# Batch 0's hs turned by SBUF transfers and VectorE's block transpose, in one Mamba-2 layer

### What is the reference?

```python
gate, hBC, dt = jnp.split(hidden_states @ in_proj_w.T, [INTER, INTER + CONV_DIM], axis=-1)
hBC = silu(causal_conv(hBC, conv_w) + conv_b)
hs, Bx, Cx = jnp.split(hBC, [INTER, INTER + G * N], axis=-1)
X = (hs * dt[..., None])                      # needed with tokens as the contracted axis
Y_diag = jnp.einsum('bclsh,bcshp->bclhp', M, X)
states = jnp.einsum('bclhn,bclhp->bchpn', B_decay, X)
y = (Y_diag + Y_off).reshape(b, L, H, P) + D_res   # D_res = D * hs, not transposed
xg = y.reshape(b, L, INTER) * silu(gate)
out = x + rms_norm_by_group(xg) * norm_weight @ out_proj_w.T + ffn(xn)
```

### What was edited?

Only batch 0 changes its way. Its raw conv goes into a buffer of its own, `hs_pre`; the silu writes it into `hs` with the columns in the order (square, chunk, token in square). Four SBUF-to-SBUF transfers (`spread`) put its 128x512 values where one block transpose of VectorE (32x32 blocks, `square_hs`) gives the turned tile in `xd`, which is then scaled by dt in place. The skip works in the new column order, and the gating brings it back into token order while it writes over the gate, from where the tile is stored. On ScalarE the silu of batch 0 comes ahead of the split of the weights' high parts. On GpSimd the gating comes ahead of the decay, the second growth scaling waits for the first mix, the low parts for the second. The spreads stand between the two growth transfers of a round. Batch 1 is turned by TensorE as before.

```diff
 SQ = 32
+SQS = CH // SQ
...
             hs = sb("hs", [P, 2, BATCH, SEQ])
-            gate = sb("gate", [P, 2, BATCH, SEQ])
+            hs_pre = sb("hs_pre", [P, SEQ])
+            hs_rows = sb("hs_rows", [P, P // SQ, NC * SQ])
             two = ExitStack()
...
             hs_bank, gate_bank = bank[:, 0:2], bank[:, 2:4]
-            names = ("tap0", "taps", "hs_ready", "gate_ready", "filled", "hs_turned", "xd_ready", "xw_ready",
+            names = ("tap0", "taps", "hs_ready", "gate_ready", "filled", "xd_ready", "xw_ready",
                      "drops0", "drops1", "exp_done", "m_ready", "states_full", "prev0", "prev_steps", "grown", "y_full",
...
+            in_order = lambda a: a.rearrange("p (c j s) -> p c j s", j=SQS, s=SQ)
+            by_square = lambda a: a.rearrange("p (j c s) -> p c j s", j=SQS, s=SQ)
+            by_block = lambda a: a.rearrange("p (j x) -> p j x", j=SQS)
+
+            def hs_raw(par_t, b):
+
+                return hs[:, par_t, b] if b else hs_pre[:]
+
             def conv(dve, t, q, b):
...
                 dve.wait_ge(s["tap0"], at("tap0", u))
-                taps_rest(dve, hs[:, q % 2, b], hs_bank[:, b], par_of(t), s["taps"], at("taps", u - 1))
+                taps_rest(dve, hs_raw(q % 2, b), hs_bank[:, b], par_of(t), s["taps"], at("taps", u - 1))
...
                 act.wait_ge(s["taps"], at("taps", u))
-                act.activation(hs[:, par_t, b], hs[:, par_t, b], ACT.Silu).then_inc(s["hs_ready"], 1)
+                if b:
+                    act.activation(hs[:, par_t, b], hs[:, par_t, b], ACT.Silu).then_inc(s["hs_ready"], 1)
+                else:
+                    after(act, "skip_added", u - 4)
+                    act.activation(by_square(hs[:, par_t, b]), in_order(hs_pre[:]), ACT.Silu).then_inc(s["hs_ready"], 1)
...
                 sb, _ = alloc(three)
+                gate = sb("gate", [P, 2, BATCH, SEQ])
                 xd = sb("xd", [P, BATCH, NC, P])
...
                 grow_loaded = [sem(f"grow_loaded{b}") for b in range(BATCH)]
-                y_bank = [bank[:, 4 + b].rearrange("p (c l) -> p c l", l=CH) for b in range(BATCH)]
+                y_bank = [by_square(bank[:, 4]), bank[:, 5].rearrange("p (c l) -> p c l", l=CH)]
+                hs_spread, hs0_turned, hs1_turned = sem("hs_spread"), sem("hs0_turned"), sem("hs1_turned")
                 turn_bank = [bank[:, 6 + b].rearrange("p (c l) -> p c l", l=CH) for b in range(BATCH)]
...
                         sp.wait_ge(s["gated"], at("gated", t * 2 + b))
-                        sp.dma_start(gated_dram[t, :, bass.ts(b, SEQ)], yg[:, b]).then_inc(gated_stored[b], 16)
-
+                        sp.dma_start(gated_dram[t, :, bass.ts(b, SEQ)], yg[:, b] if b else gate[:, t % 2, b]).then_inc(gated_stored[b], 16)
+
+                    def spread(t):
+
+                        after(sp, "hs_ready", 2 * t)
+                        if t:
+                            sp.wait_ge(hs0_turned, t)
+                        for j in range(SQS):
+                            sp.dma_start(hs_rows[bass.ts(j, SQ)], hs[:, t % 2, 0, bass.ts(j, NC * SQ)]).then_inc(hs_spread, 16)
+
+                    spread(0)
                     for b in range(BATCH):
...
                         if n < TILES:
-                            for b in range(BATCH):
-                                growth(n, b)
+                            growth(n, 0)
+                            spread(n)
+                            growth(n, 1)
                         if n + 2 <= TILES:
...
                             last = pe.transpose(turn_bank[b][:, c], hs[:, t % 2, b, bass.ts(c, CH)], ident[:])
-                        last.then_inc(s["hs_turned"], 1)
+                        last.then_inc(hs1_turned, 1)
...
                         after(pe, "xw_ready", u)
+                        if b == 0:
+                            after(pe, "prev_steps", u - 2)
                         for c in range(NC - 1):
...
-                    for b in range(BATCH):
-                        turn_hs(0, b)
+                    turn_hs(0, 1)
                     for n in range(1, TILES + 1):
...
                         if n < TILES:
-                            for b in range(BATCH):
-                                turn_hs(n, b)
+                            turn_hs(n, 1)
...
                         after(act, "filled", u)
-                        after(act, "skip_added", u - 4)
-                        tap_first(act, hs[:, t % 2, b], hs_bank[:, b], par_of(t), s["tap0"])
+                        if b:
+                            after(act, "skip_added", u - 4)
+                        else:
+                            after(act, "hs_ready", u - 2)
+                        tap_first(act, hs_raw(t % 2, b), hs_bank[:, b], par_of(t), s["tap0"])
...
                         act.wait_ge(gate_filled, u + 1)
-                        after(act, "gated", u - 4)
+                        if b:
+                            after(act, "gated", u - 4)
+                        elif t >= 2:
+                            act.wait_ge(gated_stored[b], (t - 1) * 16)
                         act.activation(gate[:, t % 2, b], gate_bank[:, b], ACT.Silu).then_inc(s["gate_ready"], 1)
...
                         if n < TILES:
+                            silu_hs(act, n, n % 2, 0)
                             after(act, "filled", 2 * n - 1)
...
                             split_hi(act, n + 1 + G, (n + 1) % 2)
-                            silu_hs(act, n, n % 2, 0)
                         for b in range(BATCH):
...
                 def _(dve):
+                    def square_hs(t):
+                        u = t * 2
+                        dve.wait_ge(hs_spread, (t + 1) * SQS * 16)
+                        after(dve, "y_full", u - 2)
+                        after(dve, "xw_ready", u - 2)
+                        dve.transpose(xd[:, 0].rearrange("p c (q i) -> p i c q", q=SQ),
+                                      hs_rows[:].rearrange("p i (c s) -> p i c s", s=SQ)).then_inc(hs0_turned, 1)
+
                     def scale_hs(t, b):
                         u = t * 2 + b
-                        after(dve, "hs_turned", u)
-                        after(dve, "y_full", u - 2)
-                        after(dve, "xw_ready", u - 2)
-                        dve.tensor_tensor(by_head(xd[:, b]), by_head(turn_bank[b]),
+                        if b == 0:
+                            dve.wait_ge(hs0_turned, t + 1)
+                        else:
+                            dve.wait_ge(hs1_turned, t + 1)
+                            after(dve, "y_full", u - 2)
+                            after(dve, "xw_ready", u - 2)
+                        dve.tensor_tensor(by_head(xd[:, b]), by_head(turn_bank[b] if b else xd[:, b]),
                                           head(dt[:, NC * b:NC * (b + 1)], t).to_broadcast([P, NC, 2, HD]),
...
                         after(dve, "y_full", u)
-                        if t:
+                        if b == 0:
+                            after(dve, "gated", u - 2)
+                        elif t:
                             dve.wait_ge(gated_stored[b], t * 16)
-                        dve.scalar_tensor_tensor(yg[:, b], hs[:, t % 2, b],
+                        flat = (lambda a: a) if b else by_block
+                        dve.scalar_tensor_tensor(flat(yg[:, b]), flat(hs[:, t % 2, b]),
                                                  par[:, t, W_D:W_D + 1],
-                                                 y_bank[b].rearrange("p c l -> p (c l)"),
+                                                 flat(bank[:, 4 + b]),
                                                  ALU.mult, ALU.add).then_inc(s["skip_added"], 1)
...
                                 skip(n - 2, b)
+                        square_hs(n - 1)
                         for b in range(BATCH):
...
                         after(pool, "gate_ready", u)
-                        pool.tensor_tensor(yg[:, b], yg[:, b], gate[:, t % 2, b], ALU.mult).then_inc(s["gated"], 1)
+                        if b:
+                            pool.tensor_tensor(yg[:, b], yg[:, b], gate[:, t % 2, b], ALU.mult).then_inc(s["gated"], 1)
+                        else:
+                            pool.tensor_tensor(in_order(gate[:, t % 2, b]), by_square(yg[:, b]), in_order(gate[:, t % 2, b]),
+                                               ALU.mult).then_inc(s["gated"], 1)
                     for n in range(1, TILES + 1):
-                        for b in range(BATCH):
-                            decay(n - 1, b)
                         if n >= 2:
...
                         for b in range(BATCH):
+                            decay(n - 1, b)
+                        for b in range(BATCH):
+                            if b:
+                                after(pool, "m_ready", 2 * (n - 1))
                             scale_c(n - 1, b)
+                        after(pool, "m_ready", 2 * (n - 1) + 1)
                         if n < TILES:
```

(2 more changed lines are left out.)

### What does the profiler show before the change?

The page is one execution under the profiler, slowest core; times in us unless marked ns, Lnnn a source line. Parts: engine busy times, 40 slices in busy tenths (PEclk is TensorE's granted clock), DMA queues, the critical chain, the costliest instruction groups (busy, mean ns, idle before and its releaser), DMA issues. The chain is left out here.

```text
span 1602.4 us, 28361 instructions
## 1 busy us (share of the span) xinstructions
PE 1582.0 (99%) x10364; PEld 1340.1 (84%) x10364; DVE 1168.2 (73%) x1991; ACT 1195.6 (75%) x2300; POOL 823.0 (51%) x506
## 2 busy tenths in 40 slices
PE   8999999999999999999999999999998999999999
PEld 6788888888888888888888888888887788888887
DVE  5877667677676767767676676767667988888874
ACT  4675688888888888888888888888888644454441
POOL 2243377676776767677676767767677100000000
PEclk9999999999999999999999999999999999999999
DMA  3022344646455554645545454555647843344411
GB/s 128 27 92 67 107 171 164 198 151 203 153 184 179 162 201 149 196 163 175 188 158 205 149 202 157 179 183 157 206 147 229 321 155 117 129 153 158 158 53 53
DMA packets 125914, 253.41 MB, mean 158 GB/s; under 512 B 8785, under 2 KB 44753, under 8 KB 123601
## 3 DMA queue, kind: packets, MB, share of 16 engines
q1 hardware_dynamic: 125776, 251.59, 46.5%
HBM read 212.76 MB, written 38.80 MB: 157 GB/s over the span
## 5 line engine op out<-in xcount | busy, mean ns | idle before, releaser
L60 PE MATMUL bank<-x_hi,w_hi 128*128 128x512 f32 x1152 | 462.3, 401 | 0.0
L62 PE MATMUL bank<-x_hi,w_lo 128*128 128x512 f32 x1152 | 449.6, 390 | 0.0
L61 PE MATMUL bank<-x_lo,w_hi 128*128 128x512 f32 x1152 | 448.8, 390 | 0.0
L263 DVE SCALAR_TENSOR_TENSOR hs<-bank,par,hs 128x511 f32<-128x511 f32 (+2 forms) x384 | 287.2, 748 | 173.2 <-ACT hs L255 164.2
L889 ACT ACTIVATE em<-rows,cs_tok 128x128 f32<-128x128 f32 x1024 | 311.9, 388 | 3.0 <-DMA rows<-cs_rows 3.0
L1039 POOL TENSOR_TENSOR cg<-grow,c_ch 128x768 f32<-128x768 f32 x128 | 295.7, 2332 | 2.7 <-DMA grow<-cs_grow 2.7
L158 POOL TENSOR_TENSOR w_lo<-w_raw,w_hi 128x1024 fp32r<-128x1024 f32 x73 | 223.6, 3064 | 103.5 <-ACT w_hi L154 103.3
L62 PEld LDWEIGHTS bank<-x_hi,w_lo 128*128 128x128 f32 x1152 | 216.5, 188 | 46.4
L61 PEld LDWEIGHTS bank<-x_lo,w_hi 128*128 128x128 f32 x1152 | 217.2, 189 | 40.7 <-issue 0.5
L60 PEld LDWEIGHTS bank<-x_hi,w_hi 128*128 128x128 f32 x1152 | 217.0, 188 | 40.4 <-issue 0.5
L1030 POOL TENSOR_TENSOR xw<-xd,to_end 128x384 f32<-128x384 f32 x128 | 104.1, 835 | 262.2 <-DVE xd L957 262.2
(11 more groups left out here) (177 smaller groups left out, 2639.9 us busy)
## 6 DMA issues: line engine op xcount, KB each, us to landing
rows<-cs_rows SPq DMA_DIRECT2D x128, 512.0 KB, 5.6
grow<-cs_grow SPq DMA_DIRECT2D x128, 384.0 KB, 7.1
w_raw<-w_pairs SPq DMA_DIRECT2D x73, 512.0 KB, 5.1
gated<-yg SPq DMA_DIRECT2D x128, 256.0 KB, 6.2
g_raw<-gated SPq DMA_DIRECT2D x15, 2048.0 KB, 8.2
cb<-w_out SPq DMA_DIRECT2D x16, 1024.0 KB, 5.0
x_plus_ffn<-m_sb SPq DMA_DIRECT2D x8, 256.0 KB, 2.0
acc<-x_plus_ffn SPq DMA_DIRECT2D x1, 2048.0 KB, 16.2
```

Of the source, the lines that this page charges most:

```text
L60: pe.matmul(out, a_hi, b_hi, start=first, stop=False)
L61: pe.matmul(out, a_hi, b_lo, start=False, stop=False)
L62: return pe.matmul(out, a_lo, b_hi, start=False, stop=last)
L263: dve.scalar_tensor_tensor(dst[:, back:], bank[:, 0:SEQ - back], now[:, TAPS - 1 - back:TAPS - back], dst[:, back:], ALU.mult, ALU.add).th ...
```

### How long did it take before?

| What | Before |
|---|---|
| time, median of 3 (lowest to highest) | 1603.97 us (1600.35 to 1604.07) |
| profiled execution's own time | 1604.14 us |
| its span | 1602.4 us |
| granted TensorE clock, mean | 0.996 of full speed |
| PE / PEld / DVE / ACT / POOL busy | 99% / 84% / 73% / 75% / 51% |
| store of a gated tile and batch, 256 KB, issue to landing | 6.2 us, median of 128 |
| growth rows, 384 KB, issue to landing | 7.1 us, median of 128 |
| mean DMA rate over the span | 158 GB/s |

### What was predicted before the run?

TensorE was taken to bound the stage changed; 1604 us less 27 for the removed transposes plus 1 for the start gave 1578 us, 8 times in 10 between 1567 and 1594, with 0.88 for faster by over 0.3%.

### Faster or slower?

The kernel now needs 1.1% less time.

The changed kernel takes 1584.76 us (median of 4, 1583.12 to 1587.34) against 1604.02 us (median of 4, 1600.35 to 1607.0): ratio 0.9887, 95% interval 0.9874 to 0.9901. It is faster by 19 us. The forecast was 1578.

The account below looks back on a forecast made before the run.

Parts of the forecast that it names:

- The main cause: TensorE, middle stage: four of eight hs transposes removed each round, 0.42 us a group, 64 rounds, 27 us saved.
- The round of 16.7 us: Middle stretch: one tile's round taken as 400 us / 24 from VectorE's 24 waits for the first tap.
- What was added stays hidden in the steady rounds: VectorE: block transpose of 711 ns and the spread's landing should be covered by 2.4 us idle a round.
- ScalarE's slack: ScalarE's work is only reordered; its slack falls from 1.7 to about 1.3 us a round, still positive.
- The new order of ScalarE's and GpSimd's work: Gating ahead of decay, low weight parts behind second mix: fits GpSimd's 4.2 us wait a round, should lessen collisions with VectorE.
- The edges of the pipeline: Only the start was counted: 1 us off the gain, as the first spread goes ahead of the rows' loads.
- a late spread: Spread lands some 3 us late, TensorE waits about 1 us in each of 64 rounds: 1640 us; slower given 0.07.

### Why was the prediction right, and where it missed?

**The main cause, right.** TensorE sets the pace of the middle stage, and the change takes four 128x128 transposes of float32 from it in each of 64 rounds. The prediction priced the four at 0.42 us and the sum at 27 us. Measured, the steady round fell from 16.50 to 16.07 us (964.26 us over 60 rounds, 990.41 before), 0.436 us a round in the mean, or 26 us over the 60. With the four transposes put back as work that nobody reads, and all else of the change kept, the round was 16.50 us again and the kernel took 1610.8 us. That one comparison shows the cause. The round of 16.7 us that the prediction counted from 24 waits in 400 us was really 16.50; it enters no term of the sum.

**What was added stays hidden in the steady rounds, right, but tighter than said.** The block transpose was priced at 0.71 us from one of the same shape and took 1.09. It writes values four apart, the other did not; no run tried that alone. The spread, the four transfers that lay the values out for the block transpose, was to be covered by 2.4 us of VectorE's idle time; VectorE waits 1.3 us a round for it. Neither reaches TensorE, which in 400 us waits for nobody. ScalarE's slack fell to 1.1 us a round, forecast 1.3.

**The new order of ScalarE's and GpSimd's work is no source of time, right.** It was expected to lessen the collisions of GpSimd and VectorE and was given no microsecond in the sum. Put into the kernel before by itself it cut the low weight parts from 3.15 to 2.37 us and the mask product from 1.56 to 1.22, and the kernel took 0.9994 of the time before (0.9984 to 1.0003). In the changed kernel the collisions lessened only in part: the mask product still took 1.48.

**The edges of the pipeline, mis-sized; this is the step that failed.** The sum held 1 us for the start and nothing for the end. Measured, the first round is 2.6 us longer and the last two 5.3 us. That is 7.9 us where 1 stood, and makes the gap between 1578 forecast and 1585 measured. In full: the stage was to gain 26 us and gained 19.4. The 60 steady rounds gave 26.15 of the 27 priced, the edges took 7.9, and the stretches before the first states and behind the last were 1.15 shorter.
- At the start one queue issues the four spread transfers (2.6 us of issue) ahead of the decay rows, which ScalarE's exponentials need, and ScalarE waits 5.9 us for the rows instead of 3.0. With the rows first, the spread came late instead, the first states came 3.4 us later, and the kernel took 1586.4 us, no gain.
- At the end a 2 MB load of output weights is issued 2.2 us before the spread of tile 62, the last but one. VectorE waits 5.7 us for that spread and TensorE 3.65. TensorE then runs on at a granted clock of 0.82 from 1192 to 1194 us, 0.50 to 1196 and 0.82 to 1198, the 0.50 being the lower level of 1.2 GHz, and of the 2.1 us by which the last round is longer about 1.5 go to that (from the first weight load of the chunk states to that of the outputs 8.63 us instead of 7.11). Moved behind the spread, the load left round 62 at 16.15 us, but a second bulk load made the last round 19.3 us. With both behind, the last two rounds fell from 35.6 to 32.1 us and the kernel took 1582.4 us; what keeps the last round 1.9 us longer than before was only read from the trace. In the kernel before, both loads were harmless (16.50 and 13.78 us): behind the output weights stood growth rows and the next weights, which landed late too (10.4 and 10.9 us after their issue), but nothing that TensorE waited for in those rounds.

The prediction named a late spread as its strongest danger, but as a steady delay of 3 us. It came as one wait of 5.7 us, at a place which the program's order of transfers shows: the bulk loads were in the code. The Trainium skill's page "DMA: Bandwidth & Descriptors", section "Queues, rings and completion order", says that each DMA engine takes up the descriptors of a ring in their order; the spread of tile 62, which landed 9.3 us after its issue behind the output weights and 4.2 us after it once they stood behind, agrees.

The two profiled spans differ by 21.0 us, 1.6 more than the stage gained. These 1.6 us lie ahead of the stage and in the output projection, where the profiled executions of the kernels tried here scatter by 3.0 and 1.4 us. They are not explained.

### What carries over to other kernels?

When one engine is busy all through a steady pipeline, work taken from it pays its own time once a round and nothing more, and relief of engines with slack pays nothing: read both off the start times of one instruction per round. When a step moves from an engine to a transfer in a shared queue, go through that queue's whole order, first round and last rounds too, and look for every bulk load ahead of the new transfer. Move all of them: moving one passed the delay on here. A pause of a busy TensorE costs its own length and then a stretch at a lower clock: 3.65 us, and 1.5 more, at round 62.

### What did the runs show of the hardware?

- A block transpose of 128x512 float32 on VectorE took 1090 ns when it wrote values four apart and 711 ns, in another stage, when it wrote them one behind the other.
- The issue of a transfer can itself be held up behind a bulk load: in four of the kernels a growth transfer took 2.55 to 4.19 us to issue behind the load of gated tiles (1 MB in pieces of 512 bytes), and about 0.5 us otherwise, and all transfers behind it in program order started later.
- Four 64 KB transfers from SBUF to SBUF, issued in 2.6 us, landed 4.6 us after their issue in the median, and 9.1 to 9.6 us after it behind the 2 MB load of the output weights.
- TensorE ran at a granted clock of 1.00 up to a pause of 3.65 us and through it, and at 0.82, 0.50 and 0.82 in the three 2 us that followed, before it was back at 1.00. A pause of 3.58 us in the run with the decay rows first was followed by 0.63 and 0.51, one of 0.44 us with both loads behind by no fall.
